# Two graph-attention and expert layers on one core: the first token pairs are normalised within the last attention group

**Trace summary.** One profiled execution on the slowest core, in us unless ns is written; L12 is line 12 of the kernel. 1 busy time (PEld: TensorE's weight loads), 2 busy tenths in 40 slices (PEclk: granted clock), 3 DMA queues, 4 the chain that ended last, 5 costly groups with the idle time before them and its releaser, 6 DMA issues.

```text
span 1413.2 us, 31628 instructions
## 1 busy us (share of the span) xinstructions
PE 1090.2 (77%) x9392; PEld 894.5 (63%) x9393; DVE 963.9 (68%) x1851; ACT 550.3 (39%) x1229; POOL 696.6 (49%) x752
## 2 busy tenths in 40 slices
PE   6999482479999962556776486489999997799995
PEld 4777372468888852345564372377879886587774
DVE  4889688847777742568897888656666654466664
ACT  3666486422222211556776575022222222122221
POOL 3577681155555527546670380142533125776652
PEclk9999755589999995888889659599999998899998
DMA  9211151045555543234452553555767433443430
GB/s 283 55 46 39 60 179 60 13 120 158 160 157 158 163 131 102 71 83 139 117 158 59 162 181 104 47 168 163 209 178 177 138 110 113 128 129 119 122 111 12
DMA packets 126095, 172.53 MB, mean 122 GB/s; under 512 B 35109, under 2 KB 94000, under 8 KB 125744
## 3 DMA queue, kind: packets, MB, share of 16 engines
q0 software_dynamic: 28288, 83.03, 21.4%
q1 hardware_dynamic: 89504, 88.22, 19.9%
q10 hardware_dynamic: 8208, 0.07, 0.9%
HBM read 100.87 MB, written 71.44 MB: 122 GB/s over the span
## 4 chain that ended last, share of the span: by engine, by line
PE 52%; issue 19%; DVE 10%; POOL 5%; ACT 5%; another core or an unknown queue 4%; DMA 2%; SPq 1%; DVEq 1%; POOLq 0%; ACTq 0%
PE bank L964 20%; PE bank L978 18%; PE bank L782 5%; PE bank L947 4%; POOL arena L649 2%; ACT b_bc L1037 1%; PE bank L810 1%; DVE X L1279 1%; DVE arena L1623 1%; DVE stats L1269 1%; PE bank L900 1%; PE bank L800 1%; DMA stage_w<-in_L_ffn_W 1%; DVE arena L1624 1%
## 5 line engine op out<-in xcount | busy, mean ns | idle before, releaser
L1187 ACT ACTIVATE arena<-bank,b1T 128x256 f32<-128x256 f32 (+1 forms) x464 | 176.0, 457 | 565.2 <-PE bank L964 360.7
L964 PE MATMUL bank<-arena,WREG 128*128 128x256 f16 (+1 forms) x2784 | 323.8, 268 | 20.5 <-issue 17.9
L978 PE MATMUL bank<-WREG,arena 128*128 x2544 | 309.4, 275 | 35.8 <-issue 32.0
L978 PEld LDWEIGHTS bank<-WREG,arena 128*128 128x128 f16 x2544 | 247.1, 99 | 80.5 <-issue 48.8
L964 PEld LDWEIGHTS bank<-arena,WREG 128*128 x2784 | 253.0, 99 | 61.0 <-issue 31.6
L1693 DVE CAST arena<-arena 128x1024 f16<-128x1024 f32 (+1 forms) x140 | 83.9, 599 | 193.2 <-ACT arena L1187 154.8
L668 POOL DMA_INDIRECT arena<-split_tokens,gather_row x136 | 130.6, 960 | 148.7 <-PE bank L947 59.5
L782 PE MATMUL bank<-wg_sb,arena 128*128 128x258 f32 x512 | 142.9, 426 | 45.4 <-ACT arena L1010 29.0
L597 POOL DMA_INDIRECT WREG<-expert_outputs,pos_both x128 | 126.9, 991 | 99.4 <-PE bank L769 38.8
L679 POOL DMA_INDIRECT X<-token_rows,gather_row x72 | 73.5, 1021 | 176.0 <-DMA first_rows<-X 83.4
L782 PEld LDWEIGHTS bank<-wg_sb,arena 128*128 128x128 f32 x512 | 103.7, 212 | 71.8 <-ACT arena L1010 33.9
(11 more groups left out here) (204 smaller groups left out, 1528.7 us busy)
## 6 DMA issues: line engine op xcount, KB each, us to landing
first_rows<-X SPq DMA_DIRECT2D x72, 257.0 KB, 4.6
expert_outputs<-arena SPq DMA_DIRECT2D x68, 256.0 KB
X<-in_x SPq DMA_DIRECT2D x16, 512.0 KB, 6.0
split_tokens<-arena SPq DMA_DIRECT2D x16, 512.0 KB, 2.9
stage_w<-in_L_ffn_W SPq DMA_DIRECT2D x16, 512.0 KB
token_rows<-X SPq DMA_DIRECT2D x8, 1024.0 KB
token_rows<-arena SPq DMA_DIRECT2D x16, 512.0 KB, 3.7
stage_w<-in_L_ffn_w SPq DMA_DIRECT2D x16, 256.0 KB, 2.7
```

The lines of the kernel that those rows point to most:

```text
L964: last = mm(hb, w1_at(L, ea, wh, kc, fc), tT[:, tb:tb + width], start=n == 0, stop=n == 3 * KC - 1)
L978: last = mm(ob[a], hsrc[:, h0:h0 + P], w2_at(L, e[a % len(e)], wh, fc), start=fc == 0 and n == 0, stop=fc == FC - 1 and n == 2)
L1187: ins = A(hid[:, h0:h0 + width], bank[2 + 2 * (u % 2) + fc // 2][:, b0:b0 + width], ACT.Gelu if L == 0 else ACT.Relu, bias=cut(b1T, ea * F ...
```

**Timings so far.**

| what | value |
|---|---|
| time, median of 3 runs | 1323.55 us (1323.51 to 1325.15) |
| span of the profiled execution | 1413.2 us |
| granted TensorE clock, mean | 0.870 |
| PE busy | 1090.2 us (77%) |
| PEld (weight loads) busy | 894.5 us (63%) |
| DVE busy | 963.9 us (68%) |
| POOL busy | 696.6 us (49%) |
| ACT busy | 550.3 us (39%) |

**Task.**

```python
def _layernorm(x, eps=1e-5):
    m = mean(x); v = var(x)
    return (x - m) / sqrt(v + eps)

# gnn: Wh = h @ W; e = (Wh @ a1)[:, :, None] + (Wh @ a2)[:, None, :]
#      (layer 1: leaky relu of e); masked by adj; softmax; elu(attention @ Wh)
# ffn: logits = y @ router; top 2 of 8 experts; sum of gate * (act(y @ w1[e] + b1[e]) @ w2[e] + b2[e])
x = x + L0_gnn(_layernorm(x), adj)
x = x + L0_ffn(_layernorm(x))        # tokens + gelu experts of 256
x = x + L1_gnn(_layernorm(x), adj)
x = x + L1_ffn(_layernorm(x))        # relu experts of 512
```

**Modification.** In both layers `y32`, `yT` and `y16` move to the second half of `WREG`, the memory of the expert weights, and pairs 0 to 3 are normalised, cast, turned and given logits within the last attention group and right behind it. The factors are made in two parts, for 48 tiles in the group before the last and for 16 behind attention, with three Newton steps on VectorE in place of ScalarE's square root and a reciprocal. The logits go to banks 2 and 3 in place of 6 and 7. In layer 0 GpSimd cuts the last expert's weights and makes the one-hot rows behind the token loop. In layer 1 ScalarE starts on the second half of the weights only when all logits are there.

```diff
-        y32 = carve(8 * D, 0)
-        y16 = carve(16 * D).bitcast(F16)
-        yT = carve(2 * 2 * D).bitcast(F16)
+        y32, yT, y16 = ring0[:, 0:8 * D], ring0[:, 8 * D:12 * D].bitcast(F16), ring0[:, 16 * D:32 * D].bitcast(F16)
 # GpSimd, layer 0
-                    cut_weights(GROUPS - 1, 0)
-                    cut_weights(GROUPS - 1, 1)
-                    pool.wait_ge(setup_dve, 2)
-                    one_hot_rows()
 ...
                 (token loop)
+                if L == 0:
+                    pool.wait_ge(setup_dve, 2)
+                    one_hot_rows()
+                    cut_weights(GROUPS - 1, 0)
+                    cut_weights(GROUPS - 1, 1)
 # TensorE
                     attend(L, g, 1)
+                    if n == GROUPS:
+                        turn_tokens(0, 0)
                     attend(L, g, 2)
                     if n < GROUPS:
                         edges(L, n)
+                    else:
+                        turn_tokens(0, 1)
+                        logits(0, 1)
                     attend(L, g, 3)
-                for q in range(8):
+                for q in (2, 3):
                     turn_tokens(0, q)
-                    if q:
-                        logits(0, q)
+                    logits(0, q)
+
+                for q in range(4, 8):
+                    turn_tokens(0, q)
+                    logits(0, q)
 # ScalarE, group loop
                     exponent(L, g)
+                    if n == GROUPS:
+                        act.wait_ge(rs2_ready[L], at(1))
+                        for q in range(2):
+                            normalise(0, q)
                     if L == 1:
                         high_part(L, g // 2, g % 2)
 ...
                     copy_probs(L, g)
+                    if n == GROUPS:
+                        normalise(0, 2)
 ...
                     exp_of_rows(L, g, 1)
+                    if n == GROUPS:
+                        normalise(0, 3)
 ...
-                act.wait_ge(var_ready[L], at(1 if L else GROUPS + 1))
-                A(col["sd"], col["var"], ACT.Sqrt, bias=eps_col[:]).then_inc(sd_ready[L], 1)
-                act.wait_ge(rs2_ready[L], at(1))
 ...
-                for q in range(4):
-                    normalise(0, q)
-                with act.Fori(1, TILES // 8) as i:
+                four_pairs(1)
+                act.wait_ge(rs2_ready[L], at(2))
+                with act.Fori(2, TILES // 8) as i:
+                    four_pairs(i)
 ...
                 if L == 1:
+                    act.wait_ge(logit_mm[1], at(TILES // 2))
                     for j in range(E):
+                        if j == E // 2:
+                            for h in range(4):
+                                act.wait_ge(y_stored[h][1], 16 + 16 * (TILES // 16))
 # VectorE
+            def token_scales(L, first, n):
+                a, b, c, d, v, r, u, m = (one(k, first, n) for k in ("mean", "tb", "tc", "td", "var", "rs2", "ta", "nm2"))
+                sums = [cut(st(k), first, n) for k in (1, 2, 4, 5)]
+                ch.wait()
+                ch.mark(tt(b, sums[0], sums[2], ALU.subtract))
+                ch.mark(tt(c, sums[1], sums[3], ALU.add))
+                ch.mark(tt(a, sums[0], sums[2], ALU.add))
+                ch.wait()
+                ch.mark(stt(d, b, 0.25, b, ALU.mult, ALU.mult))
+                ch.mark(ts(c, c, 1.0 / D, EPS, ALU.mult, ALU.add))
+                ch.wait()
+                ch.mark(tt(v, c, d, ALU.add))
+                ch.wait()
+                ch.mark(ts(r.bitcast(I32), v.bitcast(I32), -0.5, float(ROOT_GUESS), ALU.mult, ALU.add))
+                for k in range(3):
+                    ch.wait()
+                    ch.mark(tt(u, r, r, ALU.mult))
+                    ch.wait()
+                    ch.mark(stt(u, u, -0.5, v, ALU.mult, ALU.mult))
+                    ch.wait()
+                    ch.mark(stt(r, u, 1.5, r, ALU.add, ALU.mult))
+                ch.wait()
+                if L == 0:
+                    ch.mark(ts(one("rstd", first, n), r, 1.0, None, ALU.add))
+                stt(m, a, -0.5, r, ALU.mult, ALU.mult).then_inc(rs2_ready[L], 1)
 ...
+                    if g == GROUPS - 1:
+                        cut_tokens(0, 0, True)
+                        cut_tokens(0, 1, True)
                     if g:
                         second_stats(L, g - 1)
+                    if g == GROUPS - 2:
+                        token_scales(L, 0, TILES - 2 * GT)
 ...
                         add_relu(L, g, 1)
                         add_exp(L, g, 1)
+                        if g == GROUPS - 1:
+                            cut_tokens(0, 2, True)
                         add_relu(L, g, 2)
 ...
                 add_exp(L, GROUPS - 1, 3)
+                cut_tokens(0, 3, True)
                 second_stats(L, GROUPS - 1)
-                ch.wait()
-                mean_var(L)
-                rstd_of(L, 1, "rs2", "nm2")
 ...
-                for q in range(8):
+                cut_tokens(0, 4, True)
+
+                token_scales(L, TILES - 2 * GT, 2 * GT)
+                ch.mark(V.memset(ex[:], 0.0))
+                for q in range(5, 8):
                     cut_tokens(0, q, True)
```

More of the change, by code:

```diff
@@ L80, in build @@
         single_layer = {"pool_diag": 0, "pool_rstd": 0, "mask_ready": 0, "scaled": 0, "act_diag": 1, "rstd_ready": 1, "high_ready": 1, "x_plus_y": 0,
-                        "combined": 0, "gates_ready": 1, "row_done": 1, "low_mm": 1, "low_done": 1, "squares_done": 1, "mean_ready": 1}
+                        "combined": 0, "gates_ready": 1, "row_done": 1, "low_mm": 1, "low_done": 1, "squares_done": 1, "mean_ready": 1, "var_ready": 0}
         table = nc.dram_tensor("split_tokens", (TOKENS, 2 * D), F16, kind="Internal").ap()
@@ L230, in build @@
             "xT_mm", "Wh_mm", "E_mm", "PT_mm", "H_mm", "yT_mm", "logit_mm", "rank_mm", "inv_mm", "T_mm", "h_mm", "o_mm", "low_mm")]
-        (act_diag, exp_done, PT_ev, Wh_ev, elu_exp, xT_ev, y_ready, sd_ready, high_ready, e2_ready, h_act, x_plus_y, yT_act, low_done, squares_done) = by_act = [sem2(n) for n in (
-            "act_diag", "exp_done", "PT_ev", "Wh_ev", "elu_exp", "xT_ev", "y_ready", "sd_ready",
+        (act_diag, exp_done, PT_ev, Wh_ev, elu_exp, xT_ev, y_ready, high_ready, e2_ready, h_act, x_plus_y, yT_act, low_done, squares_done) = by_act = [sem2(n) for n in (
+            "act_diag", "exp_done", "PT_ev", "Wh_ev", "elu_exp", "xT_ev", "y_ready",
             "high_ready", "e2_ready", "h_act", "x_plus_y", "yT_act", "low_done", "squares_done")]
@@ L835, in _, with turn_tokens, logits @@
                 edges(L, 0)
+                def turn_tokens(i, q):
+                    pe.wait_ge(yl_ready[L], at(i * 8 + q + 1))
+                    yT_copied(pe, L, i, q - 2)
+                    for j in range(8):
+                        last = nc.tensor.transpose(bank[q % 2][:, j * (P // 2):(j + 1) * (P // 2)].bitcast(F16),
+                                                   y16[:, (8 * q + j) * P:(8 * q + j + 1) * P], ident16[:])
+                    last.then_inc(yT_mm[L], 1)
+                def logits(i, q):
+                    p = i * 8 + q - 1
+                    yT_copied(pe, L, i, q - 1)
+                    for a in range(2):
+                        for yh, kc in ((0, 0), (1, 0), (1, 1), (0, 1)):
+                            n = E if yh else 2 * E
+                            b = ((q - 1) % 2 * 8 + 4 * a + yh * KC + kc) * P
+                            last = mm(cut(bank[2 + a], p * 2 * E, n), yT[:, b:b + P],
+                                      rt16[:, (L * KC + kc) * 2 * E:(L * KC + kc) * 2 * E + n],
+                                      start=(yh, kc) == (0, 0), stop=(yh, kc) == (0, 1))
+                    last.then_inc(logit_mm[L], 1)
                 for g in range(GROUPS):
@@ L854, in _ @@
                         edges(L, n)
+                    else:
+                        turn_tokens(0, 1)
+                        logits(0, 1)
                     attend(L, g, 3)
-                def turn_tokens(i, q):
-                    pe.wait_ge(yl_ready[L], at(i * 8 + q + 1))
-                    yT_copied(pe, L, i, q - 2)
-                    for j in range(8):
-                        last = nc.tensor.transpose(bank[q % 2][:, j * (P // 2):(j + 1) * (P // 2)].bitcast(F16),
-                                                   y16[:, (8 * q + j) * P:(8 * q + j + 1) * P], ident16[:])
-                    last.then_inc(yT_mm[L], 1)
[L865 to L877, removed]
-                for q in range(8):
+                for q in (2, 3):
                     turn_tokens(0, q)
-                    if q:
-                        logits(0, q)
+                    logits(0, q)
+                for q in range(4, 8):
+                    turn_tokens(0, q)
+                    logits(0, q)
                 with pe.Fori(1, TILES // 16) as i:
@@ L899, in low_part @@
                             pe.wait_ge(low_done[1], at(2 * (j - 1) + h + 1))
```

(102 more changed lines are left out.)

**Effect.** New time over old: 0.9947, so faster.

| what | before | after |
|---|---|---|
| time, median | 1323.51 us | 1316.0 us |
| ratio, 95% interval | | 0.9947 [0.993, 0.9964] |
| span of the profiled execution | 1413.2 us | 1314.2 us |
| granted TensorE clock, mean | 0.870 | 0.882 |

One of the changed kernel's five executions took 2161.78 us, in a slower state, and is not in the ratio; the other four lie between 1313.44 and 1316.49 us. Timed once more in another round of runs, the changed kernel stood at 0.9961 [0.9947, 0.9975] of the kernel before. The two intervals share 0.9947 to 0.9964, which is 4.8 to 7.0 us. The spans differ by far more only because the profiled execution of before was itself some 90 us longer than its timed ones; the whole traces can't be subtracted.

The account below looks back on a forecast made before the run. The prediction took the path around the change as a hand-over of token pairs between VectorE, GpSimd and TensorE. Its terms, 3.5 + 3.8 + 1.3 - 1.0 = 7.6 us, about 7 expected, gave 1316.5 us, range 1310.5 to 1323.0.

Parts of the forecast that it names:

- Pairs taken early, layer 1: Layer 1, around the end of attention: moving pairs 1 to 5 into and just behind attention gains 3.8 us.
- the sixth pair's cast: First cast after the moved pairs, behind the last statistics and factors: 3.5 us earlier in layer 0, 3.8 in layer 1.
- TensorE's wait between the last two attention products: Last attention group: TensorE waits for a VectorE cast (0.43), a copy (0.69) and its transposes; delay taken as 2.2 us.
- an addition that GpSimd's weight subtraction had held for 2.62 us: Layer 1: the subtraction now comes later and frees this VectorE addition; given as reason for 3.8 us there.
- Pairs taken early, layer 0: Layer 0, around the end of attention: sixth cast at 177.4 in place of 180.91, a gain of 3.5 us.
- the factors of the first 48 tiles: In and around the last attention group: they fall into idle time of VectorE, with no charge in the sum.
- GpSimd's late work in layer 0: Work put off behind the token loop, about 14 us, runs beside VectorE's routing chain and should cost 1 us.
- The table load: Before layer 1's exponential, on the path: the 1.28 us load goes without the square root, 1.3 us in the sum.
- the sum's 7.6: Whole kernel: 3.5 + 3.8 + 1.3 - 1.0 = 7.6 us faster, with about 7 expected.

**Why the time was forecast well and its parts were not.**

**The outcome and its cause.** The time of 1316.0 us was forecast as 1316.5. It gets shorter because in layer 1 the first five of 32 token pairs run inside and right behind attention: counted from the start of the statistics in the group before the last (the common moment of all such numbers here), the token loop's last copy comes 6.2 us earlier (79.30 beside 85.53 us). Before (common moment 762.78), and then after (715.56):

```profile
848.31 1.02 ACT L1142 ACTIVATE arena<-bank 128x1024 f16<-128x1024 f16 x1 [3.95 <-PE bank L861]
```

```profile
794.86 1.02 ACT L1152 ACTIVATE WREG<-bank 128x1024 f16<-128x1024 f16 x1 [3.78 <-PE bank L839]
```

The change in layer 1 alone gave 0.996 [0.9941, 0.9979], 5.3 us; in layer 0 alone it gave 1.0009 [0.9995, 1.0022], nothing.

**Pairs taken early, layer 1: the mechanism was right, one term too large.** The forecast was 3.8 us ahead at the sixth pair's cast; 5.4 us were measured (39.59 beside 44.97). The forecast had charged 2.2 us for TensorE's wait between the last two attention products, for a cast, a copy and transposes of early pairs. In layer 1 that wait costs nothing at the end of attention. TensorE's last product does come later, but before, ScalarE had waited 1.42 us for VectorE's additions at that very place. Its last exponential starts 28.59 us after the common moment, and 28.57 us in the kernel before; the last addition ends at 31.20 and 31.18 us. Before, and then after:

```profile
791.35 0.69 ACT L1059 ACTIVATE arena<-bank,plus_one 128x512 f32<-128x512 f32 x1 [1.42 <-DVE X L1367]
```

```profile
744.15 0.69 ACT L1065 ACTIVATE arena<-bank,plus_one 128x512 f32<-128x512 f32 x1 [1.57 <-PE bank L809]
```

The forecast also credited layer 1 with 0.3 us more than layer 0, for an addition that GpSimd's weight subtraction had held for 2.62 us. That hold had cost nothing: behind the statistics that follow, VectorE waited another 0.87 us for ScalarE all the same. Without both terms the sum is 3.8 + 2.2 - 0.3 = 5.7 us, near the 5.4 us measured.

At the end of the token loop the lead is 6.2 us, and at the first expert product 4.4 us. In between VectorE now waits 2.58 us for TensorE's second product of the routing's ranks, where it had not waited before. On TensorE that product stands behind products that make the low part of an expert weight, and these waited for ScalarE's cast of that weight, which waited for the weight to arrive:

```profile
805.92 1.06 ACT L1184 ACTIVATE WREG<-stage_w 128x1024 f16<-128x1024 f32 x1 [3.18 <-DMA stage_w<-in_L_ffn_W]
...
807.61 1.10 PE L906 MATMUL bank<-stage_w,ident 128*128 128x512 f32 x2 [2.92 <-ACT WREG L1172]
...
811.99 0.69 DVE L1560 COPY arena<-bank 128x512 f32<-128x512 f32 x1 [2.58 <-PE bank L913]
```

The forecast had no such step. The wait varies: 2.49 us in the changed kernel's second trace, 0.24 us with layer 1 changed alone.

**Pairs taken early, layer 0: the step that failed.** The forecast put the factors of the first 48 tiles into idle time of VectorE and charged nothing. They held the last group up by 4.1 us (its scores at 14.65 us beside 10.54 us). With nine of these 18 steps left out, so that the root stays a first guess, the scores came at 10.80 us and the kernel went to 0.9917 [0.9891, 0.9944] of the kernel before. The idle time of VectorE at that place, before the first addition of the group before the last, was 2.42 us in the trace of before. The steps needed 6.65 us, 4.2 us over it, because GpSimd cut expert weights at the same time; 18 steps of 0.2 us would make 3.6 us. With GpSimd's cuts put behind them they took 4.1 us and the scores came at 11.11 us. Two lines of before (the idle time, the scores), and then the scores after:

```profile
144.03 0.69 DVE L1360 SCALAR_TENSOR_TENSOR X<-bank,X 128x512 f32<-128x512 f32 x1 [2.42 <-ACT arena L1059]
...
149.44 0.68 DVE L1336 SCALAR_TENSOR_TENSOR arena<-no_edge,bank 128x512 f32<-128x512 uint8 x1
```

```profile
150.59 0.69 DVE L1363 SCALAR_TENSOR_TENSOR arena<-no_edge,bank 128x512 f32<-128x512 uint8 x1 [0.76 <-PE bank L789]
```

TensorE's wait between the last two products, charged with 2.2 us, measured 0.7 us here (18.2 us from the last group's scores to its last addition, beside 17.5 us; 19.0 to 19.1 us in three other traces with layer 0 changed). The forecast of 3.5 us ahead at the sixth pair's cast becomes 3.5 + 2.2 - 0.7 - 4.1 = 0.9 us, and 0.8 us were measured (41.18 beside 42.01 us). Layer 1 has 17 of the 18 steps at the same place; they take 3.8 us there, GpSimd does nothing meanwhile, and the last group starts no later (11.46 us beside 11.90 before). The view by stretch of the changed kernel, layer 1's first factors and layer 0's routing (us, busy us of each engine with instructions, granted clock, DMA share, GB/s):

```profile
core 0: us, PE busy (x) PEld busy (x) DVE busy (x) ACT busy (x) POOL busy (x), PEclk, DMA share, GB/s
...
219.00:244.00 25.00, 1.04 (x3) 0.14 (x2) 23.04 (x49) 14.09 (x30) 7.79 (x7) 0.50 0.00 1
716.00:733.00 17.00, 10.38 (x68) 7.46 (x64) 14.59 (x39) 11.56 (x26) 0.00 (x0) 0.92 0.34 93
```

The Trainium skill, in "SBUF — State Buffer" (Who interferes with whom), says that VectorE and GpSimd share a pair of ports by an exclusive lock held for the whole instruction, and that VectorE operations with two SBUF inputs, casts and tensor_scalar can be caught by it. The trace agrees: a step of 0.19 us that was issued 0.01 us behind GpSimd's subtraction took 1.19 us and ended 0.04 us after it (141.49 beside 141.45).

**GpSimd's late work in layer 0: right.** The forecast charged 1 us for the last expert's cuts beside the routing. From the first routing step to the one-hot tables the routing takes 22.4 us before (223.05 to 245.48) and 23.8 us after (219.12 to 242.88), 1.3 us more. One multiplication grows from 0.42 to 1.26 us. Before, and then after:

```profile
226.27 0.42 DVE L1499 TENSOR_TENSOR arena<-arena,rank 128x512 f16<-128x512 f16 x1
```

```profile
221.77 1.47 POOL L574 TENSOR_TENSOR WREG<-stage_w,WREG 128x512 f16<-128x512 f32 x1
222.26 1.26 DVE L1529 TENSOR_TENSOR arena<-arena,rank 128x512 f16<-128x512 f16 x1
```

It takes back the 1.0 us by which layer 0 was ahead where the routing begins (84.76 beside 85.73 us; 0.3 us in the changed kernel's second trace).

**The table load: gone, and worth less than its length.** The forecast took the full 1.3 us of the load in front of layer 1's exponential as time on the path. What stood on the path was VectorE's wait for that exponential, 0.59 us before. After, VectorE does not wait: the exponential ends at 831.75, while VectorE is still busy with the one-hot tables. Before, and then after:

```profile
883.96 0.20 DVE L1599 TENSOR_SCALAR cols<-cols 128x64 f32<-128x64 f32 x1 [0.59 <-ACT cols L1171]
```

```profile
832.37 0.18 DVE L1629 TENSOR_SCALAR cols<-cols 128x64 f32<-128x64 f32 x1
```

So the term was at most 0.6 us in this pair of traces. The load does not set this wait alone: it was 1.0 us with layer 0 changed alone, load included, and 1.1 us with layer 1 changed alone, without a load. The exponential comes behind weight casts on ScalarE: from the token loop's last copy to it ScalarE took 35.4 us before, load included, and 36.6 us after, without it, so the remainder of that stretch grew by 2.6 us. ScalarE's waits for TensorE's products of low weight parts grew there by 1.9 us (4.6 to 6.5), those for the weights' arrival by 0.4, and 0.28 us is the new wait for the last logits. Part of the growth is TensorE's clock: its first two such products took 2.04 us at a granted clock of 0.50, the lower level (797.50 to 799.40), beside 1.15 us at 0.96 before (850.60 to 851.60). Why the clock stood lower there was not tried and stays open. The Newton steps that replace the square root are no gain by themselves: with them alone, and no pair moved, the kernel was 3.4 us slower (1.0026 [1.0009, 1.0043]). They let the factors be made in two parts, so that the early pairs can start; whether two parts with the square root kept would do better was not tried.

**The sum, and the luck in it.** Forecast were 2.5 us from layer 0 and 5.1 us from layer 1; measured alone, 1.2 us lost with an interval that holds zero, and 5.3 us gained. These make about 4 us. The two timings of the whole change, 7.0 us (0.0053 of 1323.51) and 5.2 us (0.0039 of 1320.91), have intervals that reach down to 4.8 and 3.3 us. Together they point to 5 or 6 us, not to the sum's 7.6. That the first median fell within 0.5 us of the forecast is luck: the spread of the runs, and layer 1's pairs, priced too low, which covered part of what layer 0 and the table load were priced too high. The rows up to the first expert products account for 4.1 us (4.4 in layer 1, 0.3 lost in layer 0). Where the remainder lies the traces don't show: from layer 0's common moment to layer 1's, two traces of the changed kernel already differ by 3.3 us (579.62 and 576.35).

**What to carry to other kernels.**

Work that is moved into "idle time" of an engine must be priced together with what its neighbour does in that very stretch: here a chain of small VectorE steps took 3.8 us (17 steps) in the layer where GpSimd was idle and 6.65 us (18 steps) where it was cutting weights, and only the first left the next group's start where it was. Compare two layers or two places that run the same code: where one gains and the other doesn't, the stretch that differs names a suspect, and moving the neighbour's work away tests it. A lead is worth what is left of it where it meets work that did not move with it: 6.2 us at the loop's end were 4.4 us behind the wait for a weight. When a total comes out as forecast, take the change apart all the same; here terms too small and too large partly cancelled.

**What the hardware showed that was not expected.**

A tiny VectorE step can cost as much as a large GpSimd operation beside it: 0.19 us became 1.19 us on 128x48 elements, ending with GpSimd's 1.16 us subtraction, and 0.42 us became 1.26 us in the routing. It goes the other way too: GpSimd's subtraction of 1.16 us took 1.65 us where it was issued 0.06 us behind a VectorE addition with two inputs in SBUF (layer 0, changed kernel):

```profile
145.99 0.69 DVE L1394 SCALAR_TENSOR_TENSOR X<-arena,X 128x512 f32<-128x512 f32 x1
146.05 1.65 POOL L574 TENSOR_TENSOR WREG<-stage_w,WREG 128x512 f16<-128x512 f32 x1
```
